# A hand-ordered four-layer attention kernel: own order lists for its first and last passes, and the last turn's first norm by sequence

### What is the reference?

```python
# x: (16, 256, 128) f32, ctx: (16, 64, 128) f32, mask all ones; four layers, each attends from x to ctx
def L0(h, kv):    # 16 heads of width 64
    n = h * rsqrt(mean(square(h), -1) + 1e-6) * norm_w
    q, k, v = split_heads(n @ wq), split_heads(kv @ wk), split_heads(kv @ wv)
    return h + merge(softmax(q @ k.T) @ v) @ wo
def L1(q, k):     # 16 heads of width 8, causal
    Q, K, V = q @ Wq.T + bq, k @ Wk.T + bk, k @ Wv.T + bv
    a = layer_norm(merge(softmax(causal(Q @ K.T / sqrt(8))) @ V) + q) * ln_g + ln_b
    return gelu(a @ W1.T + b1) @ W2.T + b2 + a
def L2(q, k, v):  # one head of width 128
    return softmax((q @ Wq.T + bq) @ (k @ Wk.T + bk).T) @ (v @ Wv.T + bv) + q
def L3(v, k, q):  # 16 heads of width 8; wv, wk, wq are 8x8
    a = merge(softmax(where(mask == 0, -1e20, q8 @ k8.T) / sqrt(128)) @ v8) @ w_out + b_out
    y = layer_norm(a + q) * g1 + beta1
    return layer_norm(relu(y @ w_ff1 + b_ff1) @ w_ff2 + b_ff2 + y) * g2 + beta2
x = L3(ctx, ctx, L2(L1(L0(x, ctx), ctx), ctx, ctx))
```

### What does the change do?

`passes` gives the loop the turns 1 to 5 instead of 0 to 6. What was the first loop pass (front of turn 1, back of turn 0) is now written out in the lists of "first", and what was the last loop pass (front of turn 7, back of turn 6) in those of "last", each with an order of its own. The loop's lists are turned by a few stages and some neighbours change places. A star in the TensorE list takes the place of `ROOMY`, so that the choice of region is made at each place. In the last turn `stats1` and `norm1` go sequence by sequence (`stats1_0`, `stats1_1`, `norm1_0`, `norm1_1`), and `y1T_0` waits for sequence 0 alone. No arithmetic changes.

```diff
 def passes():
-    return [("first", 0)] + [("loop", j) for j in range(TURNS - 1)] + [("last", TURNS - 1)]
+    return [("first", 0)] + [("loop", j) for j in range(1, TURNS - 2)] + [("last", TURNS - 1)]
...
-        name = word.rstrip("+-")
+        name = word.rstrip("+-*")
...
-            yield name, t
+            yield name, t, "*" in word
...
+                for l in "13":
+                    named.update(of_each("norm" + l, lambda g, l=l: norm(l, turn + 1 + g, g, g)))
...
-                    pe.wait_ge(z_ready[l], i + 1 + (g if l == "3" and turn == TURNS - 1 else 0))
+                    pe.wait_ge(z_ready[l], i + 1 + (g if turn == TURNS - 1 else 0))
```

The head, TensorE, up to `o0_0` (first):

```diff
-ctxT xnT_0 fold_k_0 fold_k_1 wvT xnT_1 wvo_0 s0_0 wvo_1 s0_1 fold_v_0 l3_small_t fold_v_1 p0T_0 l1_wT o0_0
+ctxT wvT fold_k_0 fold_k_1 xnT_0 xnT_1 wvo_0 wvo_1 s0_0 fold_v_1 s0_1 fold_v_0 l3_small_t l3_b l1_wT p0T_0 o0_0*
```

The loop, TensorE and ScalarE:

```diff
-xnT_0 fold_k_0 y1T_0 fold_k_1 y1T_1 h1_0 xnT_1 s0_0 f1_0 s0_1 s2_0 f3_1- h1_1 fold_v_0 fold_v_1 p2T_0 f1_1
-ctx1 s2_1 o2_0 p0T_0 p2T_1 s3_0 o2_1 o0_0 p0T_1 max3_0 s3_1 o0_1 st3_0 max3_1 q1_0 st3_1 pv3_0 s1_0 pv3_1
-at3_0 q1_1 at3_1 max1_0 s1_1 a3T_1 a3T_0 w3_1 st1_0 w3_0 max1_1 st1_1 ctx3 pv1_0 pv1_1 y3T_0 y3T_1 at1_0 ctxT+
-h3_0 at1_1 h3_1 f3_0
+y1T_0 fold_k_1 y1T_1 h1_0 xnT_1 s0_0 f1_0 s0_1 s2_0 f3_1- h1_1 fold_v_1 p2T_0 fold_v_0 f1_1* ctx1* s2_1* o2_0
+p0T_0 p2T_1 s3_0 o0_0 o2_1 p0T_1 max3_0 s3_1 o0_1* st3_0 max3_1 q1_0 st3_1 pv3_0 s1_0 q1_1* pv3_1 at3_0 at3_1
+max1_0* s1_1 a3T_1 a3T_0 w3_1 st1_0 w3_0 max1_1 st1_1 ctx3 pv1_0* pv1_1* y3T_0* y3T_1* at1_0 ctxT+* h3_0 at1_1
+h3_1 f3_0* xnT_0+* fold_k_0+
...
-h3_1- norm1- y1T_0 fold_k_0 xT_0 fold_k_1 bias1_0 ... st1_11 norm3 pv1_0 y3T_0 pv1_1 y3T_1 squares+ ctxT+ h3_0
+y1T_0 fold_k_1 bias1_0 ... st1_11 norm3 pv1_0 y3T_0 pv1_1 y3T_1 ctxT+ h3_0 h3_1 squares+ norm1 xT_0+ fold_k_0+
```

```diff
-(loop) y3T_0 y3T_1 at1_0 h3_0 at1_1 h3_1 f3_0 (last) f3_1- y1T_0 y1T_1 h1_0 h1_1 f1_0 f1_1 s2_0 s2_1
+(last) y3T_0-* at1_0 y3T_1-* pv1_1* h3_0- h3_1- y1T_0* at1_1 f3_0-* h1_0 y1T_1 f3_1- h1_1 f1_0* f1_1* s2_0 s2_1
...
-h3_1- norm1 y1T_0 bias1_0 y1T_1 h1_0 h1_1 bias1_1 norm4- s2_0 s2_1 p2T_0 p2T_1 max3_0 st3_00 st3_01 st3_10
-pv3_0 st3_11 pv3_1 a3T_0 a3T_1 norm3_0 y3T_0 norm3_1 y3T_1 h3_0 h3_1
+norm1_0 h3_0- h3_1- y1T_0 bias1_0 norm1_1 y1T_1 bias1_1 h1_0 h1_1 s2_0 s2_1 p2T_0 p2T_1 max3_0 st3_00 st3_01 st3_10
+pv3_0 st3_11 pv3_1 a3T_0 norm4- a3T_1 norm3_0 y3T_0 norm3_1 y3T_1 h3_0 h3_1
```

More of the change, by code:

```diff
@@ L100 @@
     "first": {
[8 rows of a table removed]
[18 rows of a table added]
     },
     "loop": {
[12 rows of a table removed]
[12 rows of a table added]
     },
     "last": {
[7 rows of a table removed]
-    },
-}
[L134 to L138, removed]
[18 rows of a table added]
+    },
+}
 FRONT_ITEMS = {*FRONT, *WEIGHTS, "xT_0", "xT_1", "squares", "bias_sums", "xn", "sums0_0", "sums0_1", "mask", "key_blocks1", "key_blocks3",
-               "stats1", "norm1", "s0_00", "s0_01", "s0_10", "s0_11", "exp0_00", "exp0_01", "exp0_10", "exp0_11",
+               "stats1", "norm1", "stats1_0", "stats1_1", "norm1_0", "norm1_1", "s0_00", "s0_01", "s0_10", "s0_11", "exp0_00", "exp0_01", "exp0_10", "exp0_11",
                "st1_00", "st1_01", "st1_10", "st1_11"}
 def passes():
-    return [("first", 0)] + [("loop", j) for j in range(TURNS - 1)] + [("last", TURNS - 1)]
+    return [("first", 0)] + [("loop", j) for j in range(1, TURNS - 2)] + [("last", TURNS - 1)]
 def items(section, turn, engine):
     for word in ORDER[section][engine].split():
-        name = word.rstrip("+-")
+        name = word.rstrip("+-*")
         t = turn + (section == "loop" and name in FRONT_ITEMS) + word.count("+") - word.count("-")
         if 0 <= t < TURNS:
-            yield name, t
+            yield name, t, "*" in word
 def bursts(section, turn):
-    return [(name, g, part, t, "big" if s in ROOMY[section] and ring == "small" else ring)
-            for s, t in items(section, turn, "tensor") for name, g, part, ring in {**WEIGHTS, **FRONT, **BACK}[s]]
+    return [(name, g, part, t, "big" if roomy and ring == "small" else ring)
+            for s, t, roomy in items(section, turn, "tensor") for name, g, part, ring in {**WEIGHTS, **FRONT, **BACK}[s]]
 class Burst:
@@ L230, in sections @@
             for section, turn in passes():
-                for s, t in items(section, turn, name):
+                for s, t, _ in items(section, turn, name):
                     stages[t][s]()
@@ L532, in stages @@
                         "stats1": lambda: power("1", turn + 1, 0, G - 1), "stats3": lambda: power("3", turn + 1, 0, G - 1), "stats4": lambda: power("4", turn + 1, 0, G - 1),
-                        **of_each("stats3", lambda g: power("3", turn + 1 + g, g, g)), **of_each("stats4", lambda g: power("4", turn + 1 + g, g, g)),
+                        **of_each("stats1", lambda g: power("1", turn + 1 + g, g, g)), **of_each("stats3", lambda g: power("3", turn + 1 + g, g, g)), **of_each("stats4", lambda g: power("4", turn + 1 + g, g, g)),
                         **of_each("norm3", gain_of_one),
@@ L668, in stages @@
                 named.update({"norm" + l: (lambda l=l: norm(l, turn + 1, 0, G - 1)) for l in "134"})
-                named.update(of_each("norm3", lambda g: norm("3", turn + 1 + g, g, g)))
+                for l in "13":
+                    named.update(of_each("norm" + l, lambda g, l=l: norm(l, turn + 1 + g, g, g)))
                 for l, scale in (("1", SCALE1), ("3", SCALE3)):
@@ L1010, in stages @@
                          "stats1": lambda: statistics("1"), "stats3": lambda: statistics("3"), "stats4": lambda: statistics("4"),
-                         **of_each("stats3", lambda g: statistics("3", g, g)), **of_each("stats4", lambda g: statistics("4", g, g)),
+                         **of_each("stats1", lambda g: statistics("1", g, g)), **of_each("stats3", lambda g: statistics("3", g, g)), **of_each("stats4", lambda g: statistics("4", g, g)),
                          **of_each("norm4", last_norm)}
```

### Where does the old version spend its time?

One profiled execution on the slowest core, in us unless ns is written; L12 is line 12 of the kernel. 1 busy time (PEld: TensorE's weight loads), 2 busy tenths in 40 slices (PEclk: granted clock), 3 DMA queues, 4 the chain that ended last, 5 costly groups with the idle time before them and its releaser, 6 DMA issues.

```text
span 618.6 us, 12863 instructions
## 1 busy us (share of the span) xinstructions
PE 550.1 (89%) x4994; PEld 433.1 (70%) x4994; DVE 441.6 (71%) x1041; ACT 376.9 (61%) x720; POOL 147.8 (24%) x164
## 2 busy tenths in 40 slices
PE   2879989989999899989999999989999999998755
PEld 2748666868867687768776787768786787767535
DVE  4286579856895879866995779776985779685543
ACT  1543457357765778368764878368754877366452
POOL 5012021204031421314031421323040421323014
PEclk9998999999999999999999999999999999999888
DMA  7300000000000100001000100000000100000001
GB/s 226 68 1 26 1 2 1 2 26 3 2 1 2 43 2 1 2 6 40 1 0 2 45 1 1 1 21 26 0 2 2 44 1 2 1 19 2 0 1 35
DMA packets 18347, 10.21 MB, mean 16 GB/s; under 512 B 3440, under 2 KB 17648, under 8 KB 18288
## 3 DMA queue, kind: packets, MB, share of 16 engines
q1 hardware_dynamic: 18288, 9.39, 5.4%
HBM read 7.28 MB, written 2.10 MB: 15 GB/s over the span
## 4 chain that ended last, share of the span: by engine, by line
PE 61%; ACT 17%; DVE 15%; issue 4%; POOL 3%; DVEq 0%; POOLq 0%
PE ps_big L1223 13%; ACT probT L605 6%; PE ps_big L1301 5%; PE ps_small L1255 5%; PE ps_big L1255 5%; DVE nmax L816 5%; ACT pre L632 5%; PE ps_big L1207 3%; PE ps_big L1286 3%; PE ps_big L1246 3%; PE ps_big L1190 3%; PE ps_small L1363 2%; PE ps_small L1355 2%; PE ps_big L1355 2%; PE ps_big L1363 2%
## 5 line engine op out<-in xcount | busy, mean ns | idle before, releaser
L816 DVE TENSOR_REDUCE nmax<-ps_big 128x16 f32<-128x1024 f32 x96 | 114.2, 1218 | 48.0 <-PE ps_big L1286 38.5
L605 ACT ACTIVATE probT<-ps_big 128x1024 f32<-128x1024 f32 x64 | 62.9, 1021 | 52.7 <-PE ps_big L1305 52.7
L502 POOL TENSOR_TENSOR early<-early,rsum 128x1024 f32<-128x1024 f32 x16 | 44.0, 2753 | 186.7 <-DVE rsum L852 186.7
L510 POOL TENSOR_TENSOR rstd<-var,half_power 128x4 f32<-128x4 f32 (+1 forms) x26 | 25.1, 967 | 141.6 <-DVE var L876 141.6
L560 ACT ACTIVATE probT<-ps_big 128x1024 f32<-128x1024 f32 x32 | 30.9, 1014 | 43.3 <-PE ps_big L1246 43.3
L616 ACT ACTIVATE hT<-ps_big,cols 128x256 f32<-128x256 f32 x128 | 50.2, 475 | 9.6 <-PE ps_big L1223 9.3
L632 ACT ACTIVATE pre<-pre,shift,rstd 128x128 f32<-128x128 f32 x92 | 37.9, 485 | 12.0 <-POOL shift L511 12.0
L590 ACT ACTIVATE early<-early,rs 128x1024 f32<-128x1024 f32 x32 | 36.4, 1148 | 8.6 <-DVE early L831 8.4
L1223 PE MATMUL ps_big<-y_hi,up_hi 128*128 128x256 f32 x128 | 39.4, 308 | 1.5 <-DVE y_lo L911 1.5
L831 DVE TENSOR_TENSOR early<-ps_big,nmax 128x1024 f32<-128x1024 f32 x32 | 39.2, 1225 | 1.1
L1301 PE MATMUL ps_big<-qT,k_blocks 32*128 32x256 f32 x512 | 35.8, 394 | 4.2 <-ACT probT L605 3.4
(11 more groups left out here) (266 smaller groups left out, 1355.2 us busy)
## 6 DMA issues: line engine op xcount, KB each, us to landing
x_in<-x SPq DMA_DIRECT2D x8, 256.0 KB, 3.5
out<-pre SPq DMA_DIRECT2D x7, 256.0 KB, 3.2
early<-L_xattn_wk SPq DMA_DIRECT2D x1, 512.0 KB, 3.7
early<-L_xattn_wq SPq DMA_DIRECT2D x1, 512.0 KB, 4.5
early<-L_xattn_wv SPq DMA_DIRECT2D x1, 512.0 KB, 6.9
early<-L_xattn_wo SPq DMA_DIRECT2D x1, 512.0 KB, 8.3
c_in<-ctx SPq DMA_DIRECT2D x8, 64.0 KB, 3.0
m_in<-mask_Bx1x1xS_if SPq DMA_DIRECT2D x8, 64.0 KB, 3.2
```

The lines of the kernel that those rows point to most:

```text
L502: pool.tensor_tensor(out=prob[:, g, 1, :].rearrange("p (h k) -> p h k", k=KL), in0=prob[:, g, 1, :].rearrange("p (h k) -> p h k", k=KL), i ...
L605: act.activation(probT[l][:, g, 4 * half:4 * half + 4, :], psum[b.region][:, :].rearrange("p (c q) -> p c q", q=QL), ACT.Exp, scale=scale) ...
L816: return dve.tensor_reduce(out=nmax[l][:, g, part * HEADS:(part + 1) * HEADS], in_=ps[:, :].rearrange("p (h k) -> p h k", k=KL), op=ALU.ma ...
```

### How fast was the old version?

| | |
|---|---|
| time, median of 3 runs | 621.74 us (619.25 to 623.03) |
| the profiled execution: time, span | 620.41 us, 618.6 us |
| TensorE (PE) busy, matmuls | 550.1 us, 89% |
| VectorE (DVE) busy | 441.6 us, 71% |
| ScalarE (ACT) busy | 376.9 us, 61% |
| GpSimd (POOL) busy | 147.8 us, 24% |
| chain that ended last, by engine | PE 61%, ACT 17%, DVE 15%, issue 4%, POOL 3% |

### Did it help?

Slower: a run takes 0.97% more time than it did.

The changed kernel took 626.99 us (median of 4 runs, 626.47 to 628.42), the kernel before 620.5 us beside it (617.47 to 623.03). The ratio is 1.0097, with a 95% interval of 1.0051 to 1.0144. The forecast was 614 us, with a range of 606 to 620. The profiled execution has a span of 624.7 us against 618.6 us.

A forecast was written before the change was run, and what follows sets the result against it. TensorE, busy 75.73 of 80 us, was taken to bound the middle of the run, so the gain had to come from the ends. 1 + 2.5 + 3 + 1 = 7.5 us off 621.7 gave 614 us, range 606 to 620.

The forecast's parts named there:

- Step 1: Five remaining loop passes: same work and mostly the same TensorE neighbours, so together they gain 1 us.
- The strongest way to the other side: Loop: TensorE waits for a region or ScalarE, 2 us more per pass, about 625 us; slower by over 1% got 0.07.
- Step 2: Head: two weight stages partly fill the first probabilities transpose's 3.3 us wait, turn 1's front overlaps better; 2.5 us gained.
- Step 3: End: last turn's first norm by sequence saves half of it and most of a 2.3 us wait, about 3 us.
- Step 4: End: turn 6's final norm, 1.52 us on the chain ahead of the layer 2 softmax, moves behind `a3T_0`; 1 us gained.

### Why was the prediction wrong?

**The main cause.** The kernel took 627.0 us in place of 620.5 because a loop pass takes 70.0 us in place of 68.7, five times: 6.15 us more. The end is 3.1 us longer as well, which cancels the 3.1 us that the head gains. About 3.8 us of the passes is one collision. With the final norm of the previous turn one place earlier in ScalarE's loop list, GpSimd's gain starts 0.18 us ahead of a small VectorE step with two inputs in SBUF (`nmax_hl`). This step then takes 1.15 us in place of 0.20 and holds back the emptying of a PSUM region that TensorE needs next. With that one pair put back the step is at 0.20 us and the five passes take 345.9 us in place of 349.8; the same swap made in the kernel before lengthens five passes from 343.6 to 347.4 us. The timed medians moved the same way but by less, from 627.0 to 625.7 us and from 621.7 to 624.15. The Trainium skill, "SBUF — State Buffer", section "Who interferes with whom", says that a VectorE instruction with two SBUF inputs contends with a GpSimd instruction that reads SBUF, and that the order of issue decides which of the two is blocked; the trace agrees, with the gain first and ending at 344.22 us, and the step ending at 344.27.

**Step 1, "the loop gives 1 us".** This failed, and it was the largest miss: -1 us was forecast and +6.15 us measured. The argument was that TensorE is busy 75.73 of 80 us at full clock and keeps nearly the same neighbours, so the order can matter little. That bounds what an order can gain and says nothing of what it can lose. The swap that cost most is not in TensorE's list at all; its own engine has slack, and it hurt through the moment at which it starts a third engine. Of the rest, the two stages that fold layer 0's values (`fold_v`), between which the new lists put a transpose, gave 0.4 us per pass when they were put together again, 1.9 us in five; why the split costs this is not shown. About 0.4 us in the five passes stays with the other changed neighbours. The strongest way to the other side that was named, TensorE waiting for a region in the new loop at 2 us more in each of five passes and 625 us, was right as to the region; the whole loss was 1.2 us per pass. That its 625 us lies near the measured 627 is luck: it counts 10 us lost in the loop and 6.5 us gained at the ends, and the ends together gained nothing (3.1 us at the head, 3.05 us lost at the end).

**Step 2, "the head gives 2.5 us".** It held in the traces only: turn 1's layer 2 softmax comes 3.1 us earlier, and the wait of the first transpose of the probabilities fell from 3.3 to 1.0 us. With the new head alone the trace was 2.5 us shorter at its end, but the timed median was 622.5 us against 621.7 (ratio 1.0007, 0.9983 to 1.0031). Nine of its ten executions had a mean granted clock of 0.961 to 0.969, most of the kernel before beside it 0.971 to 0.985; whether the new head brings the lower clock stays open.

**Step 3, "norm 1 by sequence gives 3 us at the end".** This failed, with the sign turned: from turn 6's layer 2 softmax to the end the trace takes 107.1 us against 104.0, and 104.2 us with the old end put on the changed kernel (timed: 625.4 us in place of 627.0). Most of the 3 us came from a wait that the change could not touch: the 2.3 us stand at norm 3 of the last turn, near 600 us, and are there again in the changed kernel. At norm 1 TensorE waited only 0.8 us. The forecast also halved the norm, 1.66 us, but did not follow what stands ahead of each half. Sequence 0's norm took 0.88 us and was done at 565.6 us, but its next ScalarE stage stood behind eight ReLUs, 2.91 us. VectorE's statistics of sequence 1 stood behind the same stage, and the first GELU stood behind sequence 1. It started at 575.6 us against 570.05 before, at a granted clock of 1.00. With those statistics moved one place forward, the stretch from turn 6's softmax to turn 7's took 64.7 us in place of 66.1, in one run. The waits of the transposes behind norms are 9.6 us in all and were 9.5.

**Step 4, "moving the final norm of turn 6 gives 1 us".** At most 0.3 us of it shows: the norm did leave its place ahead of the layer 2 softmax, but from the first GELU of turn 7 to the second reciprocal of that softmax the trace takes 8.1 us against 8.4. The chain there now goes through sixteen matmuls of the feed-forward (3.73 us); in the kernel before the last of these ran beside the norm of 1.52 us. No run took this move alone, so its own size is not known.

**The sum.** Forecast were 7.5 us less; the traces show -3.1 + 6.15 + 2.25 + 0.8 = 6.1 us more. With the one pair and the old end put back the kernel took 621.7 us, beside 627.2 us for the changed kernel on the same chip.

### What carries over to other kernels?

When stages change places on an engine with slack, look at what they start on another engine and at what VectorE does at that moment: here a GpSimd instruction that came 0.2 us ahead of a short VectorE step with two SBUF inputs made that step last until the GpSimd instruction ended, 1.15 us in place of 0.20. A high busy share limits what a new order can gain, never what it can lose. Before a forecast counts on a wait, look up at what time it stands: the total by line does not say which stage it belongs to. Splitting a stage by sequence gained nothing here, since the first half's followers stood behind work of another turn.

### What was not expected of the hardware?

- A 128x32 VectorE step took 1.15 to 1.21 us in place of 0.20 when it started 0.11 to 0.18 us behind a 1.28 us GpSimd instruction that reads SBUF. In the kernel before it started 0.09 to 0.15 us ahead of that instruction and took 0.20 us, and the GpSimd instruction took 1.28 to 1.29. VectorE instructions of the same kind with one input in PSUM (`pre<-ps_small,bc`, `pre<-ps_small,pre`) took their usual 0.41 and 0.42 us beside the next GpSimd instruction of 1.27 us.
- The granted clock differs at the end from kernel to kernel, though all do nearly the same work there: between 575 and 600 us it was 0.93 (before), 0.86 (changed), 0.73 (the final norm put back in ScalarE's loop list) and 0.66 (the statistics of sequence 1 moved forward), a mix of the levels 2.4 and 1.2 GHz. In the 15 us from 565 us TensorE was busy for 10.8, 11.9, 11.1 and 13.1 us in the same four. With that norm put back and otherwise the same order, the part from turn 6's layer 2 softmax to the end took 110.0 us at 0.73 against 107.1 us at 0.86. This is as large as the effects under study: the timed medians contain it, and the five loop passes of the traces, all at a clock of 1.00, do not. What decides the clock at the end stays open.
- One execution of a kernel that otherwise takes 622 us took 788.9 us, with a granted clock of 0.66 over its span and 0.65 between 90 and 600 us.
